# An eight-core recommendation tower: the second pair's layer 1 ahead of layer 2, and twelve filler matmuls placed in ones and twos

## The chip, the cores and the metric

The kernel runs on eight cores of one Trainium2 chip (two dies, cores 0 to 3 and 4 to 7). Every core takes 128 of the 1024 samples and runs the same program; no core waits for another. The metric is device time in microseconds of the slowest core. A core has TensorE (PE; PEld is its weight loading), VectorE (DVE), ScalarE (ACT), GpSimd (POOL) and SyncE (SP), each with its own queue of instructions in program order; they meet only at semaphores.

## The reference, cut to what matters

```python
e = jnp.stack([tbl_0[ids[:, 0]], ..., tbl_23[ids[:, 23]]], axis=1)     # (1024, 24, 16)
for W in (W0, W1, W2):                                                  # three layers, 64 outputs each
    Wr = W.reshape(24, H_prev, 64)
    Xk = jnp.einsum('bfd,bhd,fho->bod', X0, Xk, Wr)                     # X0 = e, Xk = e at first
    outs.append(Xk.sum(axis=2))
z = jnp.concatenate(outs, axis=1)
h = jnp.concatenate([z, dense_ctx], axis=1)                             # 192 + 16
h = jnp.maximum(h @ W_top1 + b_top1, 0.0)                               # 512
h = jnp.maximum(h @ W_top2 + b_top2, 0.0)                               # 256
y = h @ W_top3
```

## The kernel before, in words

**Lookup.** Eleven of the 24 tables are gathered by indirect DMA (GpSimd, L393), in two groups. The other thirteen, small ones, lie whole in SBUF in four banks of three or four tables (`LOOKUPS`): a one-hot matmul (L625) fetches a block of 8 or 10 rows for each sample, VectorE keeps the right row by a mask (`keep_rows`, L854), and the rows are summed away: VectorE sums banks 0 and 3 with one reduction each (`add_rows`, L864, counted in `rows_found`), GpSimd folds banks 1 and 2 by halves (`fold_rows` L411, `last_fold` L418, counted in `rows_summed`). Banks 0 and the first gathers make the first half of the features, the rest the second half.

**Split and transposes.** Each half of the embedding is split by VectorE into three bf16 parts in four dependent steps (`split`, L764 to L770, counted in `rest_step` and `parts_made`). TensorE transposes the parts (`transpose_parts`, L506, 32 small matmuls for a half); ScalarE copies the first half's result to SBUF (`copy_parts`, four chunks of 32 samples), VectorE the second half's (L776). GpSimd copies the whole embedding with its axes exchanged into `embedded_df` (L434); SP stores it to DRAM, loads it back grouped by sample (`grouped_x0`), and then issues fifteen loads of late weights. GpSimd makes a block-diagonal copy of it for each pair (`block_diagonal`, L444), after a copy of a mask (L437).

**Fills.** A fill (`fill`, L518, two matmuls) spreads rows of the transposed parts over partitions into one of eight PSUM banks, given by the list `BANK_OF`; before it writes, it waits until the last fill in that bank has been used. There are three kinds: `by_f` (a quad of features, copied to SBUF by ScalarE), `left` (copied by ScalarE) and `right` (used by VectorE, which multiplies it with its `left`: `square`, L793). The 128 samples are four chunks k; two chunks are a pair c. EARLY_FILLS are quad 0 for all chunks, FIRST_FILLS the twelve that layer 1 of pair 0 needs, MIDDLE_FILLS the other quads of pair 0, LAST_FILLS both of these for pair 1.

**Layer 1** (L527) multiplies squares by W0 into `x1_ps`; ScalarE copies it (`copy_x1`). **Layer 2**: TensorE spreads x1 over partitions (`spread_x1(c, j)`, L542, two halves j for each pair), ScalarE copies the spread for GpSimd (`copy_spread`), VectorE (L806, L809, L816) and GpSimd (L466) multiply it with the quads (`product`; five and one, then four and two of the six quads), and TensorE multiplies each product by W1 (`layer2(c, j, first, end)`, L570, one unit for each quad). VectorE's first product waits for ScalarE's copy of half of the spread (L808). GpSimd also sums x1 over d by halving (`reduce_z1`, L484).

**Layer 3 and top.** x2 is copied by ScalarE with exchanged axes, transposed in groups of eight samples (`transpose_groups`, L579; the results are copied, L944 and `copy_groups`), multiplied with the block-diagonal embedding (`interact`, L592 and L593, five interactions of 4, 4, 4, 2 and 2 groups), copied again (`copy_inter`), and multiplied by W2 (`sum_z3`, L604). The first top layer has a part from z1 and the dense input (L732) and one from z2 and z3 (L737); two more layers follow.

**Order.** There is no scheduler: the order in each engine's block is written by hand. TensorE's order around the change is L614 to L737: six fillers (`keep_warm`, L612, a matmul of zeros without a reader) behind the lookups, the first half's transposes, four early fills, eight fillers in a row once all kept rows of bank 3 are out of PSUM (L637), the second half's transposes, a wait for two of the second half's copies, eight first fills, layer 1 in three groups with fills between, and then for pair 0 one layer-2 unit at a time with one or two fills of pair 1 between (L665 to L705). VectorE's is L905 to L950, ScalarE's L1048 to L1093, GpSimd's L421 to L495.

## Time and profile before

| what | us |
|---|---|
| median of three runs (88.88 to 89.8) | 89.24 |
| the profiled execution, its own time | 88.99 |
| its span, from the first to the last instruction of its slowest core, core 1 | 87.2 |
| spans of the eight cores | 84.5 to 87.2 |
| busy on core 1: TensorE, VectorE, GpSimd, ScalarE | 69.1, 51.3, 39.7, 36.3 |

The profile is of one execution. A row of the timeline gives the start on the core's own clock, the duration, and, in brackets, how long the engine stood idle ahead of it and for whom. Rows of one line that follow each other are merged (x8), with the time from the first start to the last end; the ends of matmuls are modelled. The granted clock is the share of TensorE's 2.4 GHz that it was given; 0.5 is 1.2 GHz.

### The profile page before, as it was taken

How to read it: one execution, taken by the hardware profiler on the slowest of the kernel's cores; microseconds unless marked ns; L12 is line 12 of the kernel's file. 1: busy time of each engine (PE TensorE's matmuls, PEld its weight loads, DVE VectorE, ACT ScalarE, POOL GpSimd, SP SyncE). 2: the span in 40 equal slices, each digit the busy share in tenths (PEclk: the TensorE clock that was granted, in tenths of full speed). 3: DMA queues.
4: the chain of work that ended last, by engine and by line, in shares of the span. 5: the costliest groups of instructions: out<-in, count | busy, mean ns of one | idle time of the engine just before them, and what ended most of it. 6: DMA issues, size and time to landing. Idle time of an engine off the chain costs nothing.

```text
span 87.2 us, 1415 instructions; the slowest of 8 cores (84.5 to 87.2 us)
## 1 busy us (share of the span) xinstructions
PE 69.1 (79%) x492; PEld 34.7 (40%) x492; DVE 51.3 (59%) x108; ACT 36.3 (42%) x91; POOL 39.7 (45%) x45
## 2 busy tenths in 40 slices
PE   0006149977797999699879999977999999899981
PEld 0001049934135442233222323211333644599970
DVE  5789915959485754199677759009999700141220
ACT  0420663207900945398625134569930300540411
POOL 1377887835840191074599400008999950000000
PEclk9999999999659999999999999999999999999999
DMA  0444430405023521124910000000000000000000
GB/s 9 82 81 113 108 93 8 100 4 180 11 90 39 83 49 32 43 72 65 313 17 8 0 0 0 0 0 0 0 0 8 0 0 4 0 0 8 0 0 0
DMA packets 7891, 3.53 MB, mean 41 GB/s; under 512 B 4514, under 2 KB 7548, under 8 KB 7884
## 3 DMA queue, kind: packets, MB, share of 16 engines
q1 hardware_dynamic: 6750, 2.87, 13.6%
q10 hardware_dynamic: 782, 0.48, 2.2%
q0 software_dynamic: 352, 0.09, 1.6%
q8 instruction: 4, 0.07, 0.3%
q14 instruction: 3, 0.02, 0.1%
HBM read 3.24 MB, written 0.20 MB: 39 GB/s over the span
## 4 chain that ended last, share of the span: by engine, by line
PE 65%; ACT 11%; DVE 8%; issue 8%; DMA 5%; SPq 0%; DVEq 0%; ACTq 0%
PE x_ps L570 18%; PE x_ps L527 7%; PE x_ps L518 5%; PE spread_ps L542 5%; PE x_ps L625 5%; DMA ident<-in_identity 5%; ACT x_by_f L962 4%; DVE squares L793 4%; PE x_ps L612 4%; PE x_ps L604 3%; PE spread_ps L518 2%; ACT x_parts L962 2%; ACT x_spread_sb L962 2%; PE spread_ps L618 2%; PE x_ps L506 2%
## 5 line engine op out<-in xcount | busy, mean ns | idle before, releaser
L816 DVE TENSOR_TENSOR products<-x_by_f,spread_ps 128x1024 f32<-128x1024 f32 x17 | 19.8, 1216 | 5.1 <-issue 4.3
L570 PE MATMUL x_ps<-products,w_sb 128*64 128x512 f32 x72 | 17.7, 596 | 0.0
L466 POOL TENSOR_TENSOR pool_products<-x_by_f,x_spread_sb 128x1024 f32<-128x1024 f32 x5 | 11.8, 2368 | 12.3 <-ACT x_spread_sb L962 10.0
L518 PE MATMUL x_ps<-x_parts,selects 128*64 128x512 bf16 x64 | 11.2, 386 | 2.2 <-ACT x_by_f L962 1.3
L393 POOL DMA_INDIRECT embedded<-in_tbl,ids_sb x11 | 10.6, 963 | 5.2 <-issue 2.7
L962 ACT ACTIVATE x_by_f<-x_ps 128x512 f32<-128x512 f32 x18 | 9.8, 600 | 4.0 <-PE x_ps L518 4.0
L518 PEld LDWEIGHTS x_ps<-x_parts,selects 128*64 128x64 bf16 x64 | 3.6, 108 | 13.8 <-issue 4.9
L444 POOL TENSOR_TENSOR block_x<-grouped_x,mask 128x1536 f32<-128x1536 f32 x2 | 5.7, 2841 | 5.3 <-DMA grouped_x<-x_groups 5.3
L618 PE MATMUL spread_ps<-products,ones 128*128 128x512 bf16 (+1 forms) x4 | 1.9, 529 | 7.2 <-DVE products L888 6.9
L570 PEld LDWEIGHTS x_ps<-products,w_sb 128*64 128x64 f32 x72 | 5.2, 136 | 5.5 <-issue 3.4
L527 PE MATMUL x_ps<-squares,w_sb 96*64 96x512 f32 (+2 forms) x24 | 7.3, 596 | 0.0
L962 ACT ACTIVATE x_spread_sb<-spread_ps 128x512 f32<-128x512 f32 (+2 forms) x7 | 5.5, 782 | 3.5 <-PE spread_ps L542 2.1
L625 PE MATMUL x_ps<-products 125*128 125x128 f32 (+1 forms) x20 | 4.4, 407 | 2.9 <-issue 2.9
L518 PE MATMUL spread_ps<-x_parts,selects 128*64 128x512 bf16 x24 | 4.7, 408 | 1.9 <-ACT x_by_f L962 0.6
L570 PE MATMUL x_ps<-pool_products,w_sb 128*64 128x512 f32 x24 | 6.0, 592 | 0.0
L625 PEld LDWEIGHTS x_ps<-products 125*128 125x128 f32 x20 | 4.2, 303 | 3.5 <-issue 3.5
L542 PE MATMUL spread_ps<-x_sb,select 64*128 64x512 f32 x16 | 4.6, 637 | 0.7 <-issue 0.7
L962 ACT ACTIVATE x_by_f<-spread_ps 128x512 f32<-128x512 f32 x6 | 3.1, 593 | 4.3 <-PE spread_ps L518 4.3
L854 DVE TENSOR_TENSOR products<-x_ps,low_mask 128x128 f32<-128x128 f32 (+4 forms) x6 | 2.0, 390 | 3.9 <-issue 2.9
L962 ACT ACTIVATE inter<-x_ps 128x512 f32<-128x512 f32 (+3 forms) x5 | 2.6, 515 | 4.0 <-PE x_ps L518 4.0
L962 ACT ACTIVATE x<-x_ps 128x256 f32<-128x256 f32 x4 | 2.1, 625 | 5.0 <-PE x_ps L570 5.0
L944 DVE COPY grouped_x<-spread_ps 128x256 f32<-128x256 f32 x1 | 0.4, 425 | 6.4 <-PE spread_ps L579 6.4
(125 smaller groups left out, 111.3 us busy)
## 6 DMA issues: line engine op xcount, KB each, us to landing
top_sb<-in_top SPq DMA_DIRECT2D x1, 512.0 KB, 4.5
products<-in_tbl ACTq DMA_DIRECT2D x6, 78.1 KB
products<-in_tbl SPq DMA_DIRECT2D x7, 62.5 KB
w_sb<-in_w SPq DMA_DIRECT2D x1, 384.0 KB, 3.5
top_z<-in_top SPq DMA_DIRECT2D x1, 256.0 KB, 3.9
w_sb<-in_w SPq DMA_DIRECT2D x7, 32.0 KB, 2.2
x_groups<-embedded_df SPq DMA_DIRECT2D x1, 192.0 KB, 1.9
grouped_x<-x_groups SPq DMA_DIRECT2D x1, 192.0 KB, 3.6
```

The costliest lines, as they stand in the source:

```text
L393: nc.gpsimd.indirect_dma_start(out=embedded[:, PLACES.index(f), :], out_offset=None, in_=tables[f], in_offset=bass.IndirectOffsetOnAxis(ap ...
L444: nc.gpsimd.tensor_tensor(block_x0[:, g, 1:, :], grouped_x0[:, g, :].unsqueeze(3).broadcast_to(shape), mask[:].unsqueeze(1).unsqueeze(1).b ...
L466: nc.gpsimd.tensor_tensor(both(pool_products[:, n % POOL_RING]), pair_columns(x0_by_f[:, i, :], c), both(x1_spread_sb[:, spread % 2]), ALU ...
L518: mm = nc.tensor.matmul(fill_bank(n)[columns], selects[:, SELECTS.index((kind, which)), columns], x0_parts[:, k * BANK:(k + 1) * BANK], st ...
L527: mm = nc.tensor.matmul(x1_ps[u * HIDDEN:(u + 1) * HIDDEN, bank, :], w0_sb[0:rows, group, :], squares[0:rows, group, k * BANK:(k + 1) * BANK],
L542: nc.tensor.matmul(spread_ps[:, j, u, :], select[own, j, :], x1_sb[own, c, :], start=True, stop=True).then_inc(x1_spread, 1)
L570: mm = nc.tensor.matmul(x2_ps[u * HIDDEN:(u + 1) * HIDDEN, c, :], w1_sb[:, j, i, :], of_i[:, u, :], start=(j == 0 and i == order[0]), stop ...
L612: nc.tensor.matmul(bank, warm[:, 0:P], warm[:, P:], start=True, stop=True)
L618: nc.tensor.matmul(high_banks[:, columns], ones[:], spread_ids[:, columns], start=True, stop=True).then_inc(ids_spread, 1)
L625: mm = nc.tensor.matmul(lookup_banks[bank][:, n * rows * DIM:(n + 1) * rows * DIM], one_hot[0:HIGH, at * P:(at + 1) * P], tables_sb[at], s ...
L816: nc.vector.tensor_tensor(both(products[:, n % RING]), x0, both(spread_ps[:, j]), ALU.mult).then_inc(products_made, 1)
L962: return nc.scalar.activation(dst, src, ACT.Copy)
```

## The change

The bank list, three sets of PSUM banks and the orders of four engines change; no arithmetic does.

- VectorE sums bank 2 (`add_rows(2)`), GpSimd's three folds of it go. The second split waits for three of VectorE's sums and one of GpSimd's.
- The copy into `embedded_df` goes from GpSimd to ScalarE, behind its copies of the early fills. GpSimd's mask copy, its wait for `grouped_x0` and the first `block_diagonal` go behind its products of pair 0.
- The eight fillers go. Two stand behind the first transposes, one behind each of the first two early fills, two behind each of VectorE's three sums, one behind each of the first two steps of the second split. The fourth early fill uses another bank and waits for bank 3's kept rows.
- FIRST_FILLS run all twelve ahead of layer 1, in seven banks, with the wait for the third and fourth copied chunk in the midst of them. Layer 1 and the spreads of pair 0 get their fills in another order; ScalarE's copies of quads 2 and 3 change places with its copy of x1 and of the first spread.
- In layer 2 of pair 0 units and fills alternate in larger groups, layer 1 of pair 1 comes one or two units earlier, and the second pair's first spread is ahead of the unit and the fills that stood before it. VectorE makes the squares of groups 0 and 1 ahead of its first product of (0, 1).
- In the tail the second interaction stands whole between the halves of layer 2's last part, three of the four first-top-layer products from z1 stand ahead of the last transposes, and banks and VectorE's order of copies follow.

```diff
--- before.py
+++ after.py
@@ -72,7 +72,7 @@
...
 PARTNER_SPREADS = 3
-WARM_PARTS, WARM_SPLIT = 6, 8
+WARM_PARTS, WARM_STEP = 6, 2
 DVE_QUADS = ((5, 4), (5, 4))
@@ -198,8 +198,8 @@
...
         z1_bank = x2_ps[:, 0]
-        z3_banks = [x1_ps[:, 1], x2_ps[:, 0]]
-        mlp1_banks = [spread_ps[:, 0, 0], spread_ps[:, 0, 1], x1_ps[:, 0], spread_ps[:, 1, 0]]
+        z3_banks = [spread_ps[:, 0, 0], spread_ps[:, 0, 1]]
+        mlp1_banks = [x1_ps[:, 1], x1_ps[:, 0], x2_ps[:, 0], spread_ps[:, 1, 0]]
         mlp2_banks = [spread_ps[:, 1, 1], x2_ps[:, 1]]
@@ -273,8 +273,7 @@
...
-        BANK_OF = ([1, 2, 3, 1] + [n % 6 for n in range(len(FIRST_FILLS))] + [(4, 6, 7)[n % 3] for n in range(len(MIDDLE_FILLS))]
-                   + [7 - n % 2 for n in range(len(LAST_FILLS))])
+        BANK_OF = (1, 2, 3, 0) + (0, 1, 2, 3, 4, 5, 6, 0, 1, 2, 4, 3) + (6, 5, 6, 4, 7, 4, 6, 7) + (4, 6) + (7, 6) * 9
@@ -423,20 +422,12 @@
...
             last_fold(1, 3, 0, 4)
-            pool.wait_ge(masked_made, kept_until(2))
-            fold_rows(2, 3, slice(0, 4), slice(4, 8))
-            fold_rows(2, 4, slice(0, 2), slice(2, 4))
-            last_fold(2, 5, 0, 1)
-            pool.wait_ge(rows_summed, 2)
-            for half in range(HALVES):
-                wait_gathered(pool, half)
-            pool.wait_ge(rows_found, 2)
-            nc.gpsimd.tensor_copy(embedded_df[:], embedded[:].rearrange("p f d -> p d f")).then_inc(x0_permuted, 1)
-
-            pool.wait_ge(mask_loaded, 16)
-            nc.gpsimd.tensor_copy(block_x0[:, :, 0, :],
-                                  mask[:].unsqueeze(1).broadcast_to([P, GROUPS, GROUP])).then_inc(block_ready, 1)
-            pool.wait_ge(x0_grouped, 16)
+
+            def mask_columns():
+                pool.wait_ge(mask_loaded, 16)
+                nc.gpsimd.tensor_copy(block_x0[:, :, 0, :],
+                                      mask[:].unsqueeze(1).broadcast_to([P, GROUPS, GROUP])).then_inc(block_ready, 1)
+                pool.wait_ge(x0_grouped, 16)
@@ -485,9 +476,10 @@
...
-            block_diagonal(0)
             products_of(0, 0)
             products_of(0, 1)
+            mask_columns()
+            block_diagonal(0)
             reduce_z1(0)
@@ -611,6 +603,11 @@
...
+            def top1_of_z1(m):
+
+                nc.tensor.matmul(mlp1_banks[m][:, 0:SAMPLES], top1_z1_dense[:, m * P:(m + 1) * P], z1_dense[:],
+                                 start=True, stop=False)
+
             pe.wait_ge(warm_cleared, 1)
@@ -631,78 +628,83 @@
...
             pe.wait_ge(selects_made, 1)
-            for of in EARLY_FILLS:
-                fill(*of)
+            keep_warm(WARM_STEP, spread_ps[:, 1, 1])
+            for of in EARLY_FILLS[0:2]:
+                fill(*of)
+                keep_warm(1, spread_ps[:, 1, 1])
+            fill(*EARLY_FILLS[2])
             pe.wait_ge(masked_made, kept_until(3))
-            keep_warm(WARM_SPLIT, x1_ps[:, 1])
+            fill(*EARLY_FILLS[3])
+            for rows in (1, 2, 3):
+                pe.wait_ge(rows_found, rows)
+                keep_warm(WARM_STEP, x1_ps[:, 1])
+            for step in (4, 5):
+                pe.wait_ge(rest_step, step)
+                keep_warm(1, x1_ps[:, 1])
             transpose_parts(1, 0)
             transpose_parts(1, 1)
-            for k in (0, 1):
+            for of in FIRST_FILLS[0:5]:
+                fill(*of)
+            for k in (2, 3):
                 pe.wait_ge(parts_copied[k], 2)
-            for of in FIRST_FILLS[0:8]:
+            for of in FIRST_FILLS[5:12]:
                 fill(*of)
...
             layer1(0, 1)
-            for of in FIRST_FILLS[8:12]:
+            for of in MIDDLE_FILLS[0:2]:
                 fill(*of)
...
             layer1(1, 1)
-            for k in (2, 3):
-                pe.wait_ge(parts_copied[k], 2)
-            for of in MIDDLE_FILLS[0:2]:
-                fill(*of)
+            fill(*MIDDLE_FILLS[2])
             layer1(2, 0)
             layer1(2, 1)
+            fill(*MIDDLE_FILLS[3])
+            pe.wait_ge(x1_copied, 1)
             pe.wait_ge(select_ready, 1)
             spread_x1(0, 0)
-            for of in MIDDLE_FILLS[2:4]:
-                fill(*of)
+            fill(*MIDDLE_FILLS[4])
             spread_x1(0, 1)
-            fill(*MIDDLE_FILLS[4])
+            for of in MIDDLE_FILLS[5:7]:
+                fill(*of)
             pe.wait_ge(w1_loaded, 16)
...
             layer2(0, 0, 0, 1)
-            fill(*MIDDLE_FILLS[5])
-            layer2(0, 0, 1, 2)
-            for of in MIDDLE_FILLS[6:8]:
-                fill(*of)
-            layer2(0, 0, 2, 3)
-            for of in LAST_FILLS[0:2]:
-                fill(*of)
-            layer2(0, 0, 3, 4)
-            for of in LAST_FILLS[2:4]:
-                fill(*of)
-            layer2(0, 0, 4, 5)
+            fill(*MIDDLE_FILLS[7])
+            layer2(0, 0, 1, 3)
+            for of in LAST_FILLS[0:4]:
+                fill(*of)
+            layer2(0, 0, 3, 5)
             for of in LAST_FILLS[4:6]:
...
                 fill(*of)
-            layer2(0, 1, 0, 1)
             wait_fill_used(pe, last_in_bank(4, len(FILLS)))
...
             layer1(0, 3)
+            layer2(0, 1, 0, 1)
             for of in LAST_FILLS[8:10]:
-                fill(*of)
-            layer2(0, 1, 1, 2)
-            for of in LAST_FILLS[10:12]:
                 fill(*of)
...
             layer1(1, 3)
-            layer2(0, 1, 2, 3)
-            for of in LAST_FILLS[12:14]:
-                fill(*of)
-            layer2(0, 1, 3, 4)
+            for of in LAST_FILLS[10:12]:
+                fill(*of)
+            layer2(0, 1, 1, 3)
             layer1(2, 2)
             layer1(2, 3)
+            for of in LAST_FILLS[12:14]:
+                fill(*of)
+            layer2(0, 1, 3, 4)
+            spread_x1(1, 0)
             for of in LAST_FILLS[14:16]:
...
             layer2(0, 1, 4, 5)
-            spread_x1(1, 0)
-            for of in LAST_FILLS[16:20]:
+            for of in LAST_FILLS[16:18]:
                 fill(*of)
             layer2(0, 1, 5)
+            for of in LAST_FILLS[18:20]:
+                fill(*of)
             spread_x1(1, 1)
@@ -714,23 +716,24 @@
...
             sum_z1()
-            layer2(1, 1)
-
-            interact(1, range(CHUNK_G // 2))
+            layer2(1, 1, 0, 3)
+            interact(1, range(CHUNK_G))
+            layer2(1, 1, 3)
+
+            pe.wait_ge(z1_copied, 1)
+            pe.wait_ge(inter_copied[0], 1)
+            pe.wait_ge(inter_copied[1], 1)
+            for m in range(M1 - 1):
+                top1_of_z1(m)
             transpose_groups(1, 0)
             transpose_groups(1, 1)
-            interact(1, range(CHUNK_G // 2, CHUNK_G))
             pe.wait_ge(block_ready, 3)
...
             sum_z3(0)
-            pe.wait_ge(z1_copied, 1)
             sum_z3(1)
-
-            for m in range(M1):
-                nc.tensor.matmul(mlp1_banks[m][:, 0:SAMPLES], top1_z1_dense[:, m * P:(m + 1) * P], z1_dense[:],
-                                 start=True, stop=False)
+            top1_of_z1(M1 - 1)
             for c in range(PAIRS):
@@ -758,9 +761,9 @@
...
                 wait_gathered(dve, half)
-                dve.wait_ge(rows_found, half + 1)
+                dve.wait_ge(rows_found, 3 if half else 1)
                 if half:
-                    dve.wait_ge(rows_summed, 2)
+                    dve.wait_ge(rows_summed, 1)
                 nc.vector.tensor_copy(own[0], whole).then_inc(rest_step, 1)
@@ -909,6 +912,7 @@
...
             add_rows(3)
+            add_rows(2)
             split(1)
@@ -917,16 +921,14 @@
...
                 product(0, 0, i)
-            square(0, 2)
-            square(0, 3)
+            for group in (0, 1):
+                square(group, 2)
+                square(group, 3)
             product(0, 1, 0)
-            square(1, 2)
-            square(1, 3)
-            product(0, 1, 1)
             square(2, 2)
             square(2, 3)
-            product(0, 1, 2)
-            product(0, 1, 3)
+            for i in range(1, dve_quads(0, 1)):
+                product(0, 1, i)
             for j in range(NJ):
@@ -940,10 +942,10 @@
...
+            copy_inter(1)
             dve.wait_ge(groups_made, 3)
...
                                   ).then_inc(groups_copied[0], 1)
-            copy_inter(1)
             copy_inter(3)
@@ -1049,6 +1051,11 @@
...
                 copy_by_f(0, k)
+            for half in range(HALVES):
+                wait_gathered(act, half)
+            act.wait_ge(rows_found, 3)
+            act.wait_ge(rows_summed, 1)
+            copy(embedded_df[:], embedded[:].rearrange("p f d -> p d f")).then_inc(x0_permuted, 1)
             for k in (0, 1):
@@ -1056,11 +1063,12 @@
...
                 copy_by_f(1, k)
+            copy_by_f(2, 0)
             copy_x1(0)
+            copy_by_f(2, 1)
+            copy_by_f(3, 0)
             copy_spread(0, 0)
-            for i in (2, 3):
-                for k in (0, 1):
-                    copy_by_f(i, k)
+            copy_by_f(3, 1)
             copy_spread(0, 1)
@@ -1072,8 +1080,8 @@
...
             copy_x1(1)
-            for k in (2, 3):
-                copy_by_f(2, k)
+            copy_by_f(2, 2)
+            copy_by_f(2, 3)
             copy_spread(1, 0)
```

## Rows read from the trace of the kernel before

**Rows 1.** First line of the page: span, instructions, slowest core.
```profile
span 87.2 us, 1415 instructions; the slowest of 8 cores (84.5 to 87.2 us)
```

**Rows 2.** List of cores: span, mean granted clock of TensorE.
```profile
core 1: 87.2 us, clock 0.980
...
core 5: 85.3 us, clock 1.000
...
core 7: 86.4 us, clock 0.980
```

**Rows 3.** Windows view, core 1: stretch, its length, busy time of each engine, PEclk.
```profile
22.60:26.00 3.40, 3.35 (x9) 1.17 (x10) 2.04 (x4) 1.44 (x3) 2.11 (x5) 0.51 0.17 60
```

**Rows 4.** Timeline, core 1, front: start us, duration us, engine, line, what.
```profile
21.56 0.97 DVE L864 TENSOR_REDUCE embedded<-products 128x48 f32<-128x480 f32 x1
...
22.01 2.03 ACT L962 ACTIVATE x_by_f<-spread_ps 128x512 f32<-128x512 f32 x4
22.04 0.28 POOL L418 TENSOR_TENSOR embedded<-products 128x48 f32<-128x48 f32 x1
...
23.22 3.24 PE L612 MATMUL x_ps<-warm 128*128 128x512 bf16 x8
...
23.77 0.82 POOL L434 COPY embedded_df<-embedded 128x384 f32<-128x384 f32 x1
23.84 0.94 DVE L764 CAST parts<-embedded 128x192 bf16<-128x192 f32 x1 [1.30 <-POOL embedded L418]
...
25.61 0.36 DVE L770 TENSOR_TENSOR parts<-rest,parts 128x192 bf16<-128x192 f32 x1
...
26.39 1.00 PE L506 MATMUL x_ps<-ident_bf,parts 64*36 64x64 bf16 x32
```

**Rows 5.** Timeline, core 0: first split, second half's transposes.
```profile
15.12 0.32 DVE L764 CAST parts<-embedded 128x192 bf16<-128x192 f32 x1
...
16.28 0.36 DVE L770 TENSOR_TENSOR parts<-rest,parts 128x192 bf16<-128x192 f32 x1
...
24.31 1.00 PE L506 MATMUL x_ps<-ident_bf,parts 64*36 64x64 bf16 x32
```

**Rows 6.** Timeline, core 1, layer 2 of both pairs.
```profile
37.48 0.69 DVE L809 TENSOR_TENSOR products<-x_by_f,spread_ps 128x512 f32<-128x512 f32 x1
...
42.50 1.22 DVE L816 TENSOR_TENSOR products<-x_by_f,spread_ps 128x1024 f32<-128x1024 f32 x1 [0.67 <-ACT x_by_f L962]
...
56.65 1.13 PE L542 MATMUL spread_ps<-x_sb,select 64*128 64x512 f32 x4
...
57.85 1.02 ACT L962 ACTIVATE x_spread_sb<-spread_ps 128x1024 f32<-128x1024 f32 x1 [0.77 <-PE spread_ps L542]
...
58.96 9.14 DVE L816 TENSOR_TENSOR products<-x_by_f,spread_ps 128x1024 f32<-128x1024 f32 x8 [4.31 <-issue]
```

**Rows 7.** Chain that ended last, core 1: start us, us on it, engine, line.
```profile
35.59 1.22 PE spread_ps L542 x4
...
43.63 0.69 DVE squares L793
...
47.73 0.86 PE x_ps L570 x4
...
53.28 0.43 PE x_ps L518 x4
...
69.15 5.24 PE x_ps L570 x23
...
75.12 0.44 PE spread_ps L579 x2
...
76.00 0.23 PE x_ps L592
...
77.91 2.68 PE x_ps L604 x46
...
81.69 0.45 PE spread_ps L737 x4
```

6 lines of the change are left out of this document (3 added, 3 removed).

## Prediction, made before the changed kernel was run

> **What bounds the kernel now.** I read the list of cores first: the spans run from 84.5 to 87.2 us and core 1 sets the time [rows 1, 2]. Then I set the timelines of a late and an early core side by side. Core 1 starts the transposes of the second half's parts at 26.39 us, core 0 at 24.31 [rows 4, 5]; from there to the end core 1 takes 87.2 - 26.4 = 60.8 us and core 0 takes 85.1 - 24.3 = 60.8. So the cores differ only in the front, and behind the transposes one schedule runs on all of them. The kernel can be gained on in three places: the front of the latest core, the waits in the common schedule, and the tail.
>
> In the front, core 1's VectorE ends its own sum of bank 3 at 22.53 and then stands for 1.30 us until GpSimd has folded bank 2; its cast then takes 0.94 us, because GpSimd's copy into embedded_df starts 0.07 us ahead of it; the last split step ends at 25.97 [rows 4]. The transposes start only at 26.39, as the eight fillers run to 26.46 by the model: TensorE's clock was 0.51 of full from 22.6 to 26.0, that is at its level of 1.2 GHz nearly throughout [rows 3], and a filler takes 3.24 / 8 = 0.41 us. Cores 1 and 7 show a mean clock of 0.98 and core 5 shows 1.0 [rows 2], with the same program. Behind the transposes the chain of waits is mostly TensorE, with steps through ScalarE and VectorE between [rows 7].
>
> **The front, part by part.** VectorE now sums bank 2 itself. The reduction of 480 elements took 0.97 us [rows 4]; 384 elements in proportion are 0.78, with 0.04 for the hand-over, so the sum ends at 22.53 + 0.82 = 23.35. GpSimd's bank 1, the only fold left, ended at 22.04 + 0.28 = 22.32 and isn't late. The split then runs undisturbed if GpSimd is quiet, and it is: its next work, the first product, waits for the first spread. Core 0's first split, with a quiet GpSimd, took 15.12 to 16.64 = 1.52 us [rows 5], against 23.84 to 25.97 = 2.13 here. So the parts are ready at 23.39 + 1.52 = 24.91 and the transposes start at 24.95: 1.44 us earlier. Bounds: with a split of 2.13 and a sum of 0.97 it is 25.75 (a gain of 0.64); the lower end is a sum of half that length, 24.6 (a gain of 1.8). I take 1.44, as the nearest row for the split is the same four instructions.
>
> The trace shows cast and copy both long in one place; the Trainium skill (SBUF — State Buffer, "SBUF: two separate sides") says that VectorE and GpSimd share a port pair by an exclusive lock, so that whichever starts first keeps it for its whole instruction. By that rule the cast is 0.33 again once the copy is ScalarE's, which agrees with the first split's row, and the sum is the same.
>
> The twelve fillers replace eight, and their price is nothing as long as each ends before what it stands ahead of. Two come right behind the first transposes and one behind each of two fills, in times when TensorE waits for ScalarE's copies of 0.5 us each; ScalarE sets the pace there, and a fill that is 0.2 us late stays in front of its copy. Of the last four, two are released by the third sum at 23.35 and one each by split steps at about 23.75 and 24.25; even at 0.41 us each they end by 24.7, ahead of 24.91. The copy into embedded_df goes behind ScalarE's four copies of the first quads, which end at 22.01 + 2.03 = 24.04 [rows 4]; at 0.5 to 0.6 us (four of 512 elements take 2.03) it ends at 24.6, and GpSimd's ended at 23.77 + 0.82 = 24.59. SP, which waits for it with the store, the reload and fifteen loads, loses nothing, and ScalarE has no other work until the next fills. The mask copy and the first block product (about 3.3 us) now come behind GpSimd's products of pair 0; they are needed only by the first interaction, shortly before the last units that start at 69.15 [rows 7], and GpSimd has nothing else until the spread copy of pair 1 at 58.87 [rows 6].
>
> **The middle, walked on core 1's clock with the transposes held at 26.39.** Prices: two fills 0.43, a unit of layer 2 or a pair of layer 1 0.86, a square 0.69 [rows 7]; a spread 1.13, in front of a wait 1.22 [rows 6, 7]; a copy 0.6, at 0.48 from one to the next (four in 2.03) [rows 4]; a product 1.22, in a row 9.14 / 8 = 1.14 [rows 6]. The fills now use seven banks, the first waits for its own quarter of the parts alone, and the last two of the group no longer queue behind layer 1: the squares start at 28.57 and follow at 0.60, so the sixth ends at 28.57 + 5 x 0.60 + 0.68 = 32.25. TensorE has spent 30.15 to 32.53 on two pairs of layer 1 and three fills; the third pair is seen 1.07 later, at 33.6, the copy takes 0.6, and the first spread starts at 34.33 instead of 35.59 [rows 7]: 1.26 earlier. But ScalarE now copies a fill (quad 3) that TensorE issues behind that spread, and only then the spread: the fill at 35.44 is seen at 35.88 and copied at 36.48, the spread's half at 37.04, and the first product ends at 37.75 against 37.48 + 0.69 = 38.17 [rows 6]. Of 1.26 us 0.42 are left. The four products that follow need 4 x 1.22 and no longer the wait of 0.67 ahead of the last, which ends at 42.6 against 43.72 [rows 6]. The first square of pair 1 ends at 43.24 against 44.32 [rows 7]; TensorE, out of free banks, waits for it from 41.7, about 1.5 us. Then it has eleven fills (2.34), seven units (6.02), three pairs of layer 1 (2.58) and two waits for squares (0.63) before it: 54.88; ScalarE's copies of two fills and of x1 delay the second pair's first spread to 55.73, against 56.65 [rows 6], with one unit and two fills (1.29 us) still to do that came before it. ScalarE has two fills of quad 2 ahead of that spread's copy, which ends at 59.2 against 57.85 + 1.02 = 58.87 [rows 6]; VectorE's nine products start 0.33 later and end near 69.5, and TensorE wants the last only past 71, so this is covered. From 55.73 TensorE has two spreads (2.1), six fills (1.3), fourteen units (12.0), 0.8 of transposes and sums, waits of 0.6 for ScalarE, and two interactions of four groups (0.19 each, from ten in 1.91 us; 1.5): 74.1. The second interaction (0.76) is in it, and today's end is 69.15 + 5.24 = 74.39 [rows 7]. Gain 0.29.
>
> **The tail.** Behind the last unit come today: 0.73 us until ScalarE's copy allows transposes (half of an interaction hides there), 0.88 of transposes, 1.91 of ten groups from 76.00, sums from 77.91 to 80.6, and 1.09 for the first half of the top layer, to 81.69 [rows 7]: 7.30 us. After: 0.73, in which three of four top products stand (0.27 each, so 0.08 longer), 0.88, eight groups with short waits for the copies (1.6), 2.7, and the last product (0.27) beside ScalarE's copy of the last sums: about 0.3. That is 6.2 + 0.08, a gain of 1.02.
>
> **The sum.** 1.44 + 0.29 + 1.02 = 2.75 us. The profiled execution took 88.99 us, 1.8 more than its span [rows 1]; 88.99 - 2.75 = 86.2. The median of the three runs shown is 89.24, 0.25 above it; I stay at 86.2.
>
> **Rivals.** (1) New waits in the middle eat more than I walked. For it: the wait of 1.5 us for the square, the two late spread copies. Against it: the total of TensorE's work is unchanged, and every wait that goes is its own. If the middle gives nothing and costs another 0.6 (two such waits of 0.3), 0.9 go: 87.1; the worst I can place, the whole 1.5 us lost on top of the 0.29, gives 88.0.
>
> (2) The split gains only 0.64 on the latest core, or another core is now last because its tables come later: 86.2 + 0.8 = 87.0.
>
> (3) The clock drops in the front and is low when it costs. On core 1 it fell while TensorE ran fills with waits between, and rose after eight fillers in a row [rows 3, 4]; fillers in ones and twos are no such row. One low stretch of 3.4 us that begins with the last fillers takes in the transposes (0.6 us more) and the first fills and layer 1: half of 3.4, 1.7 us, so 87.9. If it lasts through the front end until the first spread (0.65 of transposes, 3.4 of fills, 2.6 of layer 1, all doubled, less some 1.3 of waits that shrink) it costs 5.4: 91.6, slower than before. It decides from 3.7 us of loss, thus a low stretch of over 7 us. For it: short waits between matmuls are what went ahead of the drop. Against it: the new fillers raise TensorE's busy share just there, and the dense fills behind the transposes.
>
> The Trainium skill (TensorE: Matmul & The Clock Gate, "A second HAM failure mode: psum-queue depth-cycling") speaks for it: micro-idles between groups of matmuls let the clock swing between its two levels. The same page ("What's actually happening") says that the monitor runs free of the kernel's start, which would let one program drop on cores 1 and 7 and not on core 5, as here. By that rule some drop stays possible and the time would be 87.9.
>
> (4) The change doesn't do what it says: the second pair's squares come only 1.1 us early, then less, and the time hangs on the front alone: 88.99 - 1.44 = 87.55 without the tail.
>
> **How the numbers follow.** A measurement of this kernel tells about 1% from no change, here 0.9 us: faster means below 88.35, slower above 89.9. Forecast (85.2 to 86.9): 0.58. Rivals (1), (2) and (4), all between 86.9 and 88.0: 0.27, of which 0.04 pass 88.35 together with a late core. Rival (3) with one drop: 0.09, around 87.9, a third of it past 88.35; with a long one: 0.04. More gained than I walked, under 85.2: 0.02. Faster 0.58 + 0.23 + 0.06 + 0.02 = 0.89, same 0.04 + 0.03 = 0.07, slower 0.04. The range from 85.1 to 87.8 leaves about 2 in 10 out, mostly above.
>
> **What would show it.** Right: on core 1 the split starts without a wait at about 23.4, its cast is near 0.33; the transposes follow it by 0.05; the granted clock is 1.0 on all cores in the front; the first spread comes 7.9 us behind the transposes (9.2 today), the second pair's first spread 29.3 (30.3), the last unit's end 47.7 (48.0); the last layer-2 unit to the second half of the top layer 6.3 us (7.3). Wrong: a clock below 1.0 behind the transposes, TensorE waiting for products in pair 1, or a remainder behind the transposes above 60.8 us.

## The result and the profile after

Six runs of the changed kernel have a median of 88.12 us (87.61 to 88.59), six of the kernel before beside them 89.52: a ratio of 0.988 (95% interval 0.984 to 0.993). On another chip, later, it was 87.82 against 89.48, 0.986 (0.978 to 0.993). The medians take in all runs, the ratios leave out those in which the cores of one die as a whole were slower, all of them runs of the kernel before, and so come out nearer to 1. So the change gains 1.2 to 1.4%, which is 1.0 to 1.7 us by ratios or by medians and about half of the forecast 2.75 us, and 88.12 us lies above the range of 85.1 to 87.8 us. The profiled execution took 88.17 us.

The page's line on the span, and then the list of cores of the changed kernel [rows 1, 2]:

```profile
span 86.2 us, 1420 instructions; the slowest of 8 cores (83.4 to 86.2 us)
```

```profile
core 1: 85.5 us, clock 1.000
core 2: 86.2 us, clock 0.979
...
core 4: 83.4 us, clock 1.000
```

Core 1, slowest before, is 1.7 us shorter; core 2, whose clock fell, is last now. The timeline of core 1 (start, length, engine and line, instruction, in brackets the idle time ahead of it and what ended it) shows the front undisturbed and the common schedule behind it [rows 4, 6, 7]:

```profile
21.48 1.68 DVE L867 TENSOR_REDUCE embedded<-products 128x48 f32<-128x480 f32 x2
...
23.25 0.32 DVE L767 CAST parts<-embedded 128x192 bf16<-128x192 f32 x1
...
24.41 0.36 DVE L773 TENSOR_TENSOR parts<-rest,parts 128x192 bf16<-128x192 f32 x1
24.83 1.01 PE L498 MATMUL x_ps<-ident_bf,parts 64*36 64x64 bf16 x32 [0.30 <-DVE parts L773]
...
32.32 0.60 ACT L964 ACTIVATE x_sb<-x_ps 128x512 f32<-128x512 f32 x1 [0.30 <-PE x_ps L519]
...
33.16 1.22 PE L534 MATMUL spread_ps<-x_sb,select 64*128 64x512 f32 x4 [0.71 <-ACT x_sb L964]
...
34.76 0.60 ACT L964 ACTIVATE x_by_f<-x_ps 128x512 f32<-128x512 f32 x1 [1.36 <-PE x_ps L510]
35.26 1.08 ACT L964 ACTIVATE x_spread_sb<-spread_ps 128x512 f32<-128x512 f32 x2
...
35.88 0.69 DVE L812 TENSOR_TENSOR products<-x_by_f,spread_ps 128x512 f32<-128x512 f32 x1 [0.80 <-ACT x_spread_sb L964]
...
41.01 0.68 DVE L796 TENSOR_TENSOR squares<-x_by_f,x_ps 96x512 f32<-96x512 f32 x1
...
41.74 0.41 PE L510 MATMUL x_ps<-x_parts,selects 128*64 128x512 bf16 x2 [1.13 <-DVE squares L796]
...
54.35 1.13 PE L534 MATMUL spread_ps<-x_sb,select 64*128 64x512 f32 x4 [0.69 <-ACT x_sb L964]
...
59.23 1.13 PE L534 MATMUL spread_ps<-x_sb,select 64*128 64x512 f32 x4
...
71.21 1.99 PE L562 MATMUL x_ps<-pool_products,w_sb 128*64 128x512 f32 x8
73.14 0.94 PE L608 MATMUL x_ps<-z_dense,top_z_dense 80*128 80x128 f32 x6
...
75.02 0.28 PE L584 MATMUL spread_ps<-block_x,grouped_x 128*64 128x104 f32 x1 [0.17 <-DVE grouped_x L947]
...
76.40 2.96 PE L596 MATMUL spread_ps<-inter,w_sb 128*64 128x64 f32 x48
...
79.76 0.91 PE L740 MATMUL x_ps<-z,top_z 128*128 128x128 f32 x6
```

Counted from the start of the transposes, in us (forecast from the prediction's walk and its last part):

```
                                   before   forecast   after
second half's parts ready, core 1   25.97     24.91    24.77   (from the span's start)
first spread                         9.2       7.9      8.33   33.16 - 24.83
first product ends                  11.78     11.36    11.74   35.88 + 0.69 - 24.83
second pair's first spread          30.3      29.3     29.52
last layer-2 unit ends              48.0      47.7     48.37
span's end                          60.8      59.5     60.67   85.5 - 24.83
```

The last line is the one to see. From the transposes to the end all eight cores take 60.59 to 60.72 us after and 60.70 to 60.83 before. That remainder doesn't depend on how late a core is, so, as long as the clock holds behind the transposes, it measures middle and tail to 0.05 us in one profile (the medians over the cores in two profiles of the changed kernel are 60.65 and 60.64): they gained 0.14 us, not 1.31.

Core 2's timeline and its clock (busy time of TensorE, its granted clock and the DMA share in three stretches) [rows 3, 4]:

```profile
22.94 2.67 PE L604 MATMUL x_ps<-warm 128*128 128x512 bf16 x8
...
23.45 0.36 DVE L773 TENSOR_TENSOR parts<-rest,parts 128x192 bf16<-128x192 f32 x1
...
25.54 0.64 PE L498 MATMUL x_ps<-ident_bf,parts 64*36 64x64 bf16 x19
```

```profile
20.40:21.20 0.80, 0.80 (x5) 0.95 0.79 265
21.20:24.40 3.20, 3.20 (x11) 0.50 0.11 39
24.40:25.20 0.80, 0.80 (x4) 0.91 0.03 10
```

Its parts are ready at 23.81, nearly 1 us ahead of core 1's, but its transposes start at 25.54. The clock is at 1.2 GHz from 21.2 to 24.5; the fills ahead end so late that all of VectorE's sums are done, and the eight late fillers run in a row, at half clock. In 12 runs of the changed kernel seven cores showed such a fall (3.4 a run in the 42 runs of the kernel before), and in six of the 12 the slowest core was one of them: 88.07 to 88.64 us, against 87.61 to 87.92 in the other six.

### The profile page after: what moved, and what is told of

Its sections match the earlier page's. It is cut to its first block, busy times and chain, and to the rows that moved or that the text cites. A ratio compares the mean times of both kernels' runs of the same rounds, so it can differ in the third digit from the quotient of the medians.

```text
span 86.2 us, 1420 instructions; the slowest of 8 cores (83.4 to 86.2 us)
## 1 busy us (share of the span) xinstructions
PE 70.0 (81%) x496; PEld 34.5 (40%) x496; DVE 49.9 (58%) x109; ACT 36.2 (42%) x92; POOL 37.4 (43%) x41
## 4 chain that ended last, share of the span: by engine, by line
PE 64%; ACT 9%; DMA 9%; issue 7%; DVE 7%; SPq 2%; DVEq 0%
PE x_ps L562 17%; DMA products<-in_tbl 9%; PE x_ps L510 5%; PE x_ps L519 5%; PE x_ps L622 5%; PE spread_ps L510 4%; ACT x_by_f L964 4%; PE spread_ps L534 4%; PE spread_ps L596 3%; PE spread_ps L604 3%; DVE products L819 3%; PE x_ps L604 3%; DVE squares L796 2%; PE x_ps L498 2%; ACT x_spread_sb L964 2%
## 5 line engine op out<-in xcount | busy, mean ns | idle before, releaser
L819 DVE TENSOR_TENSOR products<-x_by_f,spread_ps 128x1024 f32<-128x1024 f32 x17 | 19.6, 1215 | 3.9 <-issue 3.9
L562 PE MATMUL x_ps<-products,w_sb 128*64 128x512 f32 x72 | 18.6, 599 | 0.1
L448 POOL TENSOR_TENSOR pool_products<-x_by_f,x_spread_sb 128x512 f32<-128x512 f32 x1 | 1.3, 1289 | 16.4 <-ACT x_spread_sb L964 16.4
L519 PE MATMUL x_ps<-squares,w_sb 96*64 96x512 f32 (+2 forms) x24 | 6.2, 592 | 0.0
L964 ACT ACTIVATE x_parts<-x_ps 36x512 bf16<-36x512 bf16 x4 | 2.0, 583 | 6.8 <-PE x_ps L498 6.8
L964 ACT ACTIVATE x_spread_sb<-spread_ps 128x1024 f32<-128x1024 f32 (+2 forms) x6 | 4.9, 831 | 0.0
```

Of the source, the lines that this page charges most:

```text
L519: mm = nc.tensor.matmul(x1_ps[u * HIDDEN:(u + 1) * HIDDEN, bank, :], w0_sb[0:rows, group, :], squares[0:rows, group, k * BANK:(k + 1) * BANK],
L562: mm = nc.tensor.matmul(x2_ps[u * HIDDEN:(u + 1) * HIDDEN, c, :], w1_sb[:, j, i, :], of_i[:, u, :], start=(j == 0 and i == order[0]), stop ...
L819: nc.vector.tensor_tensor(both(products[:, n % RING]), x0, both(spread_ps[:, j]), ALU.mult).then_inc(products_made, 1)
L964: return nc.scalar.activation(dst, src, ACT.Copy)
```

## The experiments

Fifteen runs, each beside the kernel before on its chip. "Remainder" is from the transposes of the second half to the span's end, on the cores whose clock holds there (of e4 also on the others); "falls" are cores with a mean clock under 0.99, in a run.

```
                                       remainder   falls a run   median us (runs)   before beside it
before                                   60.8         3.4
after                                    60.66        0.6         88.12, 87.82 (12)     89.52, 89.48
e1 front alone                           60.8         0.25        87.88 (4)             89.48
e2 tail alone                            60.97        3.4         89.86 (11)            89.48
e3 middle alone                          60.39        2.5         88.69 (10)            89.48
e4 after, no late fillers                60.65 / 62   4.0         89.18 (5)             89.48
e5 after, interaction as cover           60.0         1.0         87.54 (2)             89.49
e6 after, spread's copy first            59.9         1.5         88.40 (2)             89.49
e7 after, second spread first            61.2         0.5         88.48 (2)             89.49
e8 after, five late fillers              60.65        0.75        87.90 (4)             89.49
e9 e5, e6 and e8 together                59.27        0.3         86.21 (6)             89.48
e11 e9 and one unit moved                58.4         0.2         85.41 (6)             89.48
e12 after without one wait               60.5         0           87.42 (2)             89.48
f1 after, no early fillers               60.64        2.5         88.73 (4)             89.17
f2 after, copy on GpSimd                 60.65        0.7         88.93 (3)             89.17
f3 after, GpSimd's order of before       60.66        0.7         88.14 (3)             89.17
```

**The change in three.** e1 to e3 put one part each into the kernel before: the hunks of the sums, the split's waits, embedded_df, GpSimd's order and the fillers; those of the top products, the interaction and its banks; and the rest. Typical lines:

```diff
# e1
             add_rows(3)
+            add_rows(2)
             split(1)
...
# e2
-            layer2(1, 1)
+            layer2(1, 1, 0, 3)
+            interact(1, range(CHUNK_G))
+            layer2(1, 1, 3)
...
# e3
+            copy_by_f(2, 0)
             copy_x1(0)
+            copy_by_f(2, 1)
+            copy_by_f(3, 0)
             copy_spread(0, 0)
```

Expected of e1: 

> The kernel before with the change's front alone (VectorE sums bank 2, ScalarE makes embedded_df, GpSimd's new order, the twelve fillers; middle and tail as before). Theory P (the prediction's step: each filler ends before what it stands ahead of): the transposes of the second half start 0.05 us behind the last split step on every core, no core's clock is below 1.0 there, and the time falls by 1.44 us. Theory Q (fillers pile up): where TensorE ends the early fills after VectorE's sums, the eight late fillers run in a row, 1.6 us at full clock and 2.7 at half, and the transposes start 0.2 to 0.8 us behind the parts, on a core whose clock falls 1.2 to 1.8 us behind; the slowest core is one with a fallen clock; the time falls by 0.6 to 1.0 us. Both: from the transposes' start to the span's end 60.8 us, as before.

Of e2: 

> The kernel before with the change's tail alone (second interaction whole inside the last units, three top products early, other banks, VectorE's copies in the other order). From the transposes' start to the span's end, 60.8 us before. Theory P (the prediction's prices: 1.02 off behind the last unit, 0.76 for the interaction inside): 60.5. Theory Q (the profile after: 0.5 off behind the last unit, and the 0.76 are paid in full inside): 61.05, so the tail alone makes the kernel slower by some 0.25 us. Theory R (inside the units TensorE would wait for products anyway, which hides the interaction): 60.3 or less.

Of e3: 

> The kernel before with the change's middle alone (order of fills, layer 1, spreads and units, banks, VectorE's and ScalarE's order). From the transposes' start to the span's end, 60.8 us before. Theory P (the prediction's walk, 1.05 off without the interaction): 59.75. Theory Q (ScalarE's copies of fills ahead of the spreads' copies eat most of the earlier squares): 60.4, with the first product 0.0 to 0.1 us earlier and the copy of the second pair's first spread ending 0.5 us later than before, both counted from the transposes. Theory R (nothing is left): 60.8.

The front alone gives, as far as four runs tell, what the whole change gives: 87.88 us, a ratio of 0.9885 (0.974 to 1.003). Early cores show the pile at full clock; the timeline of core 0 in e1:

```profile
21.83 1.90 PE L604 MATMUL x_ps<-warm 128*128 128x512 bf16 x8
21.88 0.36 DVE L771 TENSOR_TENSOR parts<-rest,parts 128x192 bf16<-128x192 f32 x1
23.66 1.01 PE L498 MATMUL x_ps<-ident_bf,parts 64*36 64x64 bf16 x32
```

The parts are ready at 22.24, the transposes wait 1.42 us for eight fillers. That pile is theory Q, with one difference: only one core fell in four runs, so the slowest core mostly had no pile. The time doesn't decide between the theories: by the medians it fell by 1.6 us, near theory P's 1.44, by the ratio by 1.0, and the interval takes in no change. The tail alone takes 60.97 us, 0.17 more than before, near theory Q's 61.05 (61.8 on core 4, whose clock fell behind its transposes): the tail is no gain. On core 1 of e2 the last unit

```profile
70.80 2.00 PE L570 MATMUL x_ps<-pool_products,w_sb 128*64 128x512 f32 x8
```

ends at 72.80 - 24.07 = 48.73, 0.73 later than before, so the interaction is paid in full inside; behind it the tail gains 0.5. The middle alone gains 0.41 (Q: 0.4), where the walk had 1.05; on core 0 the first product comes 0.11 us earlier than before and the copy of the second pair's first spread ends 0.46 later, both counted from the transposes, also as in theory Q. The three together make 60.8 + 0.17 - 0.41 = 60.56; measured 60.66.

**Which fillers hold the clock.** e4 drops the last loop of the late fillers, e8 halves those behind the sums, f1 drops the early ones:

```diff
# e4
-            for rows in (1, 2, 3):
-                pe.wait_ge(rows_found, rows)
-                keep_warm(WARM_STEP, x1_ps[:, 1])
-            for step in (4, 5):
-                pe.wait_ge(rest_step, step)
-                keep_warm(1, x1_ps[:, 1])
# e8
-                keep_warm(WARM_STEP, x1_ps[:, 1])
+                keep_warm(1, x1_ps[:, 1])
# f1
-            keep_warm(WARM_STEP, spread_ps[:, 1, 1])
             for of in EARLY_FILLS[0:2]:
                 fill(*of)
-                keep_warm(1, spread_ps[:, 1, 1])
```

Of e4: 

> The changed kernel without the eight fillers behind the sums and split steps (the first four stay). Theory Q (these eight only delay, the clock falls with or without them): the transposes start within 0.1 us of the parts on every core, 0.2 to 0.8 earlier than with them on cores 4 to 7; from the transposes to the end 60.7 us on cores with full clock; the slowest core's span 85.4 to 86.2, the time 0.3 to 0.8 us under the changed kernel's. Theory C (they hold the clock up): the clock is down on most cores while the transposes and the first fills run, those cores take 0.5 to 1.7 us longer from the transposes to the end, and the time is that of the changed kernel or above it by up to 1 us.

Of e8: 

> The changed kernel with one filler behind each of VectorE's three sums in place of two, so five late fillers in place of eight. Theory Q (the pile is what delays early cores, the number that holds the clock is smaller than eight): cores with early sums start the transposes 0 to 0.2 us behind the parts in place of 0.2 to 0.8 (at full clock), remainder 60.66 on all cores, clocks as with eight; the slowest core's span 85.4 to 86.0. Theory C (each filler counts for the clock): it falls on half of the cores or more, which then take 1.3 to 1.6 us longer from the transposes to the end, as without the eight fillers, and the time is 88.5 to 89.2 us.

Of f1: 

> The changed kernel without the four early fillers (two behind the first transposes, one behind each of two early fills); the eight late ones stay. Theory Q (the late fillers alone keep the clock, as the front is shorter): the clock falls on about one core in a run, as with all twelve (0.7 a run in the runs so far), and the time is the changed kernel's, 87.6 to 88.6. Theory C (the four early ones stand just where it falls): it falls on two to four cores in a run, as in the kernel before (3.5), and the slowest core starts the transposes 0.5 to 1.5 us late: 88.3 to 89.3.

For e4 theory C holds and theory Q falls. The timeline of core 5 and its clock:

```profile
24.70 0.36 DVE L767 TENSOR_TENSOR parts<-rest,parts 128x192 bf16<-128x192 f32 x1
25.11 1.11 PE L498 MATMUL x_ps<-ident_bf,parts 64*36 64x64 bf16 x32 [2.16 <-DVE parts L767]
```

```profile
25.00:26.00 1.00, 0.89 (x32) 0.93 0.13 49
26.00:27.00 1.00, 0.86 (x9) 0.50 0.48 152
```

TensorE stands idle for 2.16 us ahead of the transposes; they start on time, but the clock falls in their midst, and the remainder is 61.9 to 62.3 on six cores and 60.65 on the two that keep their clock. So the late fillers earn their place. Five do as well as eight (e8, theory Q): 6 falls in the 16 runs of all kernels with five (e8, e9, e11), against 18 in the 30 of those with eight late and four early ones; the delay in e8 is 0.05 to 0.08 on six cores, 0.66 and 0.23 on two early ones (in e9 and e11 single cores still start 0.5 to 1.5 late, so a shorter pile is left). Without the early four theory C holds: in each of the four runs of f1 the slowest core had fallen. On its core 7

```profile
22.85 3.35 PE L604 MATMUL x_ps<-warm 128*128 128x512 bf16 x8
...
26.13 1.01 PE L498 MATMUL x_ps<-ident_bf,parts 64*36 64x64 bf16 x32
```

the clock is 0.50 from 23 to 25 and the pile takes 3.35 us. Both groups are needed.

**The copy into embedded_df, and GpSimd's order.**

```diff
# f2: on GpSimd, behind its folds; the five lines on ScalarE go
+            pool.wait_ge(rows_found, 3)
+            nc.gpsimd.tensor_copy(embedded_df[:], embedded[:].rearrange("p f d -> p d f")).then_inc(x0_permuted, 1)
# f3
+            mask_columns()
+            block_diagonal(0)
             products_of(0, 0)
             products_of(0, 1)
-            mask_columns()
-            block_diagonal(0)
```

Of f2: 

> The changed kernel with the copy into embedded_df back on GpSimd, behind VectorE's third sum. Theory Q (as the prediction read the rows of before: the copy holds up the split's cast when both run): cast 0.9 us and the split 2.1 in place of 1.5 on cores where the fillers don't pile up, which start the transposes 0.5 to 0.6 us later; the remainder stays 60.66; the time 0.3 to 0.6 us above the changed kernel's. Theory S (now both are released by the same sum, the cast comes first and the copy waits for it): cast 0.33, transposes as in the changed kernel, the same time. For the 0.16 us outside the span: about 1.8 us outside, as in the kernel before, if ScalarE's copy is its cause, 1.95 if not.

Of f3: 

> The changed kernel with GpSimd's mask copy and first block product again ahead of its products of the first pair. Theory Q (they were off the path either way, as the first interaction comes only at 66 us): remainder 60.66 within 0.1. Theory S (moving them behind the products was needed, because the earlier first spread would find GpSimd busy): remainder 60.8 or more. For the 0.16 us outside the span: 1.8 if GpSimd's order is its cause, 1.95 if not.

Core 5 of f2:

```profile
23.38 0.33 DVE L772 CAST parts<-embedded 128x192 bf16<-128x192 f32 x1
23.46 0.94 POOL L429 COPY embedded_df<-embedded 128x384 f32<-128x384 f32 x1 [1.08 <-DVE embedded L872]
23.74 0.93 DVE L774 TENSOR_TENSOR rest<-embedded,parts 128x192 f32<-128x192 f32 x1
...
25.41 1.00 PE L503 MATMUL x_ps<-ident_bf,parts 64*36 64x64 bf16 x32 [0.29 <-DVE parts L778]
```

The size of theory Q, at another instruction: on seven of the cores the cast now comes first and is short, and the subtraction behind it takes 0.93 us in place of 0.48. On core 2 the copy starts first, as in the kernel before, and the cast takes 0.96:

```profile
20.89 0.83 POOL L429 COPY embedded_df<-embedded 128x384 f32<-128x384 f32 x1
20.96 0.96 DVE L772 CAST parts<-embedded 128x192 bf16<-128x192 f32 x1 [0.84 <-POOL embedded L417]
```

Either way GpSimd's copy costs the split some 0.45 to 0.6 us. The rule that the prediction cites from the Trainium skill (SBUF — State Buffer, "SBUF: two separate sides"), that whichever starts first keeps the shared ports for its whole instruction, agrees in which instruction loses; in size it doesn't quite: held on core 5 until the copy's end at 24.40, the subtraction with its own 0.48 would end at 24.88, and it ended at 24.67. Cores 5 and 7 of f2 start the transposes 0.38 and 0.45 us later than those of f3, on the same chip; three runs each are too few to see it in the time. In f3 the remainder doesn't change (theory Q): that order was off the path.

**The middle's losses.**

```diff
# e6
+            copy_spread(0, 0)
             copy_by_f(3, 0)
-            copy_spread(0, 0)
# e12
-            pe.wait_ge(x1_copied, 1)
             pe.wait_ge(select_ready, 1)
# e7
+            spread_x1(1, 1)
             for of in LAST_FILLS[18:20]:
                 fill(*of)
-            spread_x1(1, 1)
```

Of e6: 

> The changed kernel with ScalarE's copy of the first spread ahead of its copy of the fill of quad 3 that TensorE issues behind that spread. Theory Q (that copy order is where the earlier squares are lost): the first product ends 0.75 us earlier, 11.0 us behind the transposes in place of 11.74; TensorE's wait of 1.13 us for the square of the second pair shrinks to 0.4, and the remainder from the transposes to the end falls from 60.66 to 59.9 to 60.1. Theory S (it is given back in the second pair, where ScalarE's copies set the pace): the first product 0.75 earlier, the remainder 60.5 or more.

Of e12: 

> The changed kernel without the wait for the copy of x1 that it puts ahead of the wait for the select matrix (the spread itself waits for that copy too, so the order of the work is the same). Theory Q (two waits one behind the other ahead of the spread cost the 0.24 us from the copy's end to the spread's start, where before it was 0.10): 0.10 again, and the remainder 0.1 to 0.15 us lower, 60.5. Theory S: 0.24 and 60.66 as with it.

Of e7: 

> The changed kernel with the second pair's second spread ahead of the last two fills on TensorE. Theory Q (TensorE waits there for ScalarE's copies of quad 3, up to 58.4 us on core 1, with the spread idle behind them): the remainder falls by 0.3 to 0.5 us, from 60.66 to 60.2 to 60.35. Theory S (the last fills are then late for VectorE's and GpSimd's products of quad 4, and TensorE waits for those): 60.66 or more.

Core 0 of e6, whose transposes start at 24.44:

```profile
34.04 1.29 ACT L964 ACTIVATE x_spread_sb<-spread_ps 128x512 f32<-128x512 f32 x2 [1.02 <-PE spread_ps L534]
...
34.67 0.69 DVE L812 TENSOR_TENSOR products<-x_by_f,spread_ps 128x512 f32<-128x512 f32 x1
...
40.63 0.41 PE L510 MATMUL x_ps<-x_parts,selects 128*64 128x512 bf16 x2 [1.13 <-DVE squares L796]
```

The first product ends at 35.36 - 24.44 = 10.92 in place of 11.74, and 0.76 of it reaches the end: 59.9. Nothing downstream takes it back, so theory S falls; but the wait of 1.13 us for the square is unchanged, where theory Q had 0.4, as the whole schedule moves with the first product. In e12 the spread

```profile
33.02 1.22 PE L534 MATMUL spread_ps<-x_sb,select 64*128 64x512 f32 x4 [0.56 <-issue]
```

starts 0.10 us behind the copy's end (32.92) and 0.16 is gained. e7 went the other way, by 0.5; its core 1:

```profile
61.08 1.94 PE L562 MATMUL x_ps<-products,w_sb 128*64 128x512 f32 x8 [0.96 <-ACT x_by_f L964]
```

The last fills come late, and the unit that needs their bank waits 0.96 us until ScalarE has copied them: theory S in the time, though the wait is for the bank and not for products.

**The tail, and all together.** e5 takes the interaction out of the units again and lets it and two top products cover waits; e9 is e5, e6 and e8; e11 uses the wait of 1.13 us.

```diff
# e5
-            interact(1, range(CHUNK_G))
             layer2(1, 1, 3)
+            interact(1, range(CHUNK_G // 2))
...
-            for m in range(M1 - 1):
+            for m in (0, 2):
                 top1_of_z1(m)
             transpose_groups(1, 0)
             transpose_groups(1, 1)
+            interact(1, range(CHUNK_G // 2, CHUNK_G))
# e11
-            for of in LAST_FILLS[0:4]:
+            for of in LAST_FILLS[0:3]:
                 fill(*of)
-            layer2(0, 0, 3, 5)
+            layer2(0, 0, 3, 4)
+            fill(*LAST_FILLS[3])
+            layer2(0, 0, 4, 5)
```

Of e5: 

> The changed kernel with the second interaction taken out of the last units: its first half and two of the four top products stand where TensorE waits for ScalarE's copies of x2, its second half behind the last transposes, the other two top products beside the copy of the last sums; VectorE's copies again in the order of before. Theory Q (inside the units the interaction covers no wait and costs its whole 0.76 us; 1.76 us of movable work against 1.25 us of waits in the tail): from the transposes to the end 60.4 us in place of 60.66, and the last unit ends 0.76 us earlier, counted from the transposes. Theory R (inside, it hides in waits for products): the last unit's end stays and the remainder is 60.9 or more.

Of e9: 

> The changed kernel with three of the edits above together: second interaction as cover in the tail, the spread's copy ahead of the fill's, one filler behind each sum. Theory Q (the middle's and the tail's losses are each in one place and independent): remainder from the transposes to the end 60.66 - 0.65 - 0.75 = 59.25 us on all cores, the slowest core without a fallen clock 84.1 to 84.3, with one about 1.2 more; the time 1.4 us under the changed kernel's on the same chip, some 86.0 to 87.0. Theory S (one hides the other, as the tail is set by ScalarE anyway): remainder 59.6 or more.

Of e11: 

> The three edits and one more: of the second pair's first four fills TensorE issues three, then a unit of layer 2 (0.86 us) that stood behind the fourth, then the fourth, which waits 1.13 us for VectorE's first square of the second pair. Theory Q (the unit fits into that wait, and the rest follows): remainder 0.8 us lower, 58.4 us, in place of 59.25. Theory S (ScalarE's copies in the second pair set the pace and take it back): remainder 58.9 to 59.25.

Of the changed kernel beside them: 

> The changed kernel itself, beside the others on one chip. Theory Q: remainder 60.66 us on all cores; the clock falls on 0 to 2 of its cores in the front, in place of 2 to 5 of the kernel before; where one falls, its fillers run in a row at half clock and that core is the slowest; the time 87.6 to 88.6.

Core 3 of e5, transposes at 25.05:

```profile
70.78 1.94 PE L562 MATMUL x_ps<-pool_products,w_sb 128*64 128x512 f32 x8
...
76.00 0.22 PE L596 MATMUL spread_ps<-inter,w_sb 128*64 128x64 f32 x1
```

The last unit ends at 72.72 - 25.05 = 47.67, 0.70 earlier than after, and the sums start 3.3 us behind it (76.00; after 76.40 - 73.20 = 3.2). The remainder is 60.0, better than theory Q's 60.4: interaction and top products hide in the tail's waits nearly whole. The run moves both at once, so their shares are not told apart. e9 takes 59.27, the sum of its parts, and 86.21 us, a ratio of 0.967 (0.962 to 0.973); the changed kernel beside it 87.82, with a remainder of 60.59 to 60.71 and three falls in six runs, as its theory Q has it. e11 takes 58.4 and 85.41 us, 0.958 (0.952 to 0.963), faster than both kernels; on its core 1 the unit stands in the wait, of which 0.27 are left:

```profile
39.85 1.03 PE L562 MATMUL x_ps<-pool_products,w_sb 128*64 128x512 f32 x4
...
41.15 0.41 PE L510 MATMUL x_ps<-x_parts,selects 128*64 128x512 bf16 x2 [0.27 <-DVE squares L799]
```

## Why the prediction missed

The direction was right, the size twice too large. Three terms of the sum were mis-sized: the fillers' price, put at nothing, in the front, the "Gain 0.29" of the middle, and the "gain of 1.02" of the tail. The profiled execution took 88.17 us, 1.97 more than the forecast 86.2, and the steps add up to it: front 0.59, middle 0.66, tail 0.52, outside the span 0.18. Middle and tail miss their 1.18 on every core; the front misses by much only in the half of the runs in which the clock of the slowest core falls (in the others by 0 to 0.4, from spans of 85.6 to 86.0 less the remainder).

**Front: 0.85 of 1.44 on the slowest core.** The terms for the split were right (transposes of core 1 at 24.83 against 24.95, cast 0.32; embedded_df took 0.86 where 0.5 to 0.6 were put, without harm). The step that failed is that the fillers' "price is nothing as long as each ends before what it stands ahead of". That they end in time was walked on core 1 alone, where the sums come last. On cores with earlier sums the fills in front end later than the sums, every wait is already fulfilled, and the fillers "in ones and twos" are eight in a row again. Harmless at full clock, as those cores have time; with a fallen clock that core is last (core 2: 1.73 us late). Of rival (3) the fall came, on one core rather than on the latest, and its price wasn't half of a low stretch behind the transposes but the pile ahead of them. The other price is real where the clock falls later: in e4 it is 1.2 to 1.6 us, against the 1.7 put.

**Middle: 0.37 lost in place of 0.29 gained.** With the interaction's 0.76 set aside it gained 0.39, and 0.41 in e3, of 1.05. The miss is no single break of the walk but a chain of small terms. The copy of x1 came 0.28 later than walked (32.32 - 24.83 = 7.49 against 33.6 - 26.39 = 7.21), and from its end to the spread 0.24 passed where the walk put 0.13; without the second wait it is 0.10 (e12). So the first product was 0.38 late. VectorE's next four made that good (4.61 us against 4.88). Then the second pair's spreads came 0.18 and 0.36 late (the second if the walk's waits of 0.6 for ScalarE stand ahead of it), and the units behind the second took 0.3 more than walked (59.23 to 73.20 = 13.97 against 13.7); what made these was not tried. The walk's own sum to that first spread is 0.07 off: 43.24 + 2.34 + 6.02 + 2.58 + 0.63 = 54.81, not 54.88. ScalarE's copy order and the wait for the square stood in the walk as costs to be borne; e6 and e11 show that they were worth 0.76 and 0.87 us.

**Tail: 0.5 of 1.02.** From the last unit's end to the top layer's second half the sum put "6.2 + 0.08"; it took 79.76 - 73.20 = 6.56. The first groups wait 0.17 for VectorE's copy, which half an interaction covered before (75.02), and 0.4 stands behind the sums where 0.3 was put. Of the old 7.30, 0.17 was an overlap: the timeline of core 1 before starts that second half at 81.52, not at the 81.69 of the chain.

```profile
81.52 0.61 PE L737 MATMUL spread_ps<-z,top_z 128*128 128x128 f32 x4
```

The more telling mistake is where the interaction went: 0.76 paid inside for a tail that gains 0.5. The prediction's own numbers made the two a net gain of 0.26; e2 shows a loss of 0.17, and e5 a gain of 0.66 once the interaction and two top products stand in waits.

**Outside the span.** The prediction carried 1.8 us over. All kernels with the new front show 1.91 to 2.13, all others 1.75 to 1.88, without overlap. f2 and f3 clear ScalarE's copy and GpSimd's order: with either put back, 2.01 to 2.13 stay outside. Which other part of the front it is stays open.

Rival (4), that "the time hangs on the front alone" (87.55), came nearest in what happened: the second pair's squares came 1.07 us early, as walked (41.69 - 24.83 = 16.86 against 44.32 - 26.39 = 17.93), its first spread only 0.74, and middle and tail together gave 0.14. The six runs whose slowest core had not fallen took 87.61 to 87.92. Rival (1), new waits in the middle, came near with its upper end of 88.0, but the middle is only a third of the miss. Rival (2) did not come: the latest core's split gained all that was forecast, and the other core that was last was late by its fillers and not by its tables.

## What to carry to other kernels

Move work only into a wait: an instruction that covers a wait is free, and inside a row of busy TensorE units it costs its whole length, whatever the stage that it leaves seems to gain. Walk an order for the early cores as well as for the latest: instructions that are spaced by semaphores run in a heap where the semaphores are already set, and a heap costs most where the clock has fallen. If one stretch runs alike on all cores, its length (here from one transposition to the end) measures an edit to 0.05 us in one run, where the total time needs many.

## What the runs showed of the hardware

The late cores lose their time at one place. On core 1 of the changed kernel, and then on core 4:

```profile
17.94 0.49 PE L498 MATMUL x_ps<-ident_bf,parts 64*36 64x64 bf16 x11
18.79 0.19 PE L498 MATMUL x_ps<-ident_bf,parts 64*36 64x64 bf16 x1 [0.36 <-issue]
19.54 0.71 PE L498 MATMUL x_ps<-ident_bf,parts 64*36 64x64 bf16 x20 [0.56 <-issue]
19.57 1.25 DVE L857 TENSOR_TENSOR products<-x_ps,low_mask 128x320 f32<-128x320 f32 x4 [2.59 <-remote]
```

```profile
17.58 1.00 PE L498 MATMUL x_ps<-ident_bf,parts 64*36 64x64 bf16 x32
```

TensorE stops twice within one row of transposes, with nothing to wait for that the profile shows, and VectorE stands for 2.59 us; core 4 has no such pause, and its parts are ready 2.6 us earlier. All seven falls of the clock in the 12 runs of the changed kernel are on cores 0 to 3, which in its two profiles have the pause or a late start there; on the chips where cores 4 to 7 were the late ones, e1 and f1 fell only on those. But a fall doesn't need the pause: core 7 of the kernel before fell [rows 2] with its 32 transposes in one row of 0.99 us, and so did cores 0 and 3 of e4. Nor does a late start bring one: cores 5 to 7 in the second profile of the changed kernel start these transposes at 19.1 to 19.6 us and kept their clock. What makes the pause wasn't tried, and the cause of the fall stays open. The Trainium skill (TensorE: Matmul & The Clock Gate, "What's actually happening") has the monitor run free of the kernel's start; that one program fell on cores 2, 0, 3 or 1, or on none, from run to run agrees with it.
